# A table sets the order of score, maximum and projection work within each step of a causal attention kernel

### What does this kernel compute?

```python
qkv = jnp.einsum('bne,fe->bnf', xn, w_qkv)
q, k, v = jnp.split(qkv, 3, axis=-1)
q = to_heads(q) * d ** (-0.5); k = to_heads(k); v = to_heads(v)
sim = jnp.einsum('bhqd,bhkd->bhqk', q, k)
sim = jnp.where(causal_mask, neg, sim)
attn = jax.nn.softmax(sim, axis=-1)
out = jnp.einsum('bhqk,bhkd->bhqd', attn, v)
x = _layernorm(x + out)
```

### What was edited?

From block 2 on (step 10) a string of 534 letters gives each step a pattern of seven numbers: units between the two scores, units behind the second score, whether the last of these is relayed, units behind av, whether the first of these is relayed, the place of the projections (0 ahead of the scores, 1 between them, 2 ahead of av, 3 behind av, 4 at the end), and whether turns go ahead of the late units. The letter `a`, which stands 255 times, is two units in the order of before. The kinds of operations and their shapes stay; which units are relayed from block 2 on is set by the table alone. The ring banks are assigned by the same function as before, from the new order.

```diff
--- before.py
+++ after.py
@@ -57,6 +57,30 @@
 COPIED = ("norm", "qk", "v", "maxT", "acc", "acc_copy")
 INTRO_QK = 2
 SCALE_LEAD, NORM_LEAD = 4, 2
+
+
+
+
+
+PATTERNS = {
+    "a": (0, 1, 0, 1, 1, 2, 0), "b": (0, 1, 0, 1, 0, 2, 0), "c": (0, 0, 0, 0, 0, 2, 0), "d": (1, 0, 0, 0, 0, 2,
+    0), "e": (0, 1, 0, 0, 0, 2, 0), "f": (1, 2, 0, 0, 0, 1, 0), "g": (0, 2, 1, 1, 1, 2, 0), "h": (0, 2, 0, 1, 1,
+    2, 0), "i": (0, 2, 0, 0, 0, 2, 0), "j": (1, 1, 0, 1, 1, 2, 0), "k": (0, 1, 0, 2, 0, 2, 0), "l": (1, 2, 0, 1,
+    1, 1, 0), "m": (1, 1, 0, 0, 0, 2, 0), "n": (1, 2, 1, 1, 1, 1, 0), "o": (1, 2, 0, 1, 1, 2, 0), "p": (1, 2, 1,
+    1, 1, 2, 0), "q": (0, 2, 1, 1, 0, 2, 0), "r": (1, 2, 0, 2, 0, 1, 0), "s": (1, 2, 1, 0, 0, 1, 0), "t": (0, 1,
+    0, 2, 1, 2, 0), "u": (1, 1, 0, 1, 1, 0, 0), "v": (1, 2, 0, 0, 0, 2, 0), "w": (0, 2, 0, 1, 0, 2, 0), "x": (0,
+    2, 0, 2, 1, 2, 0), "y": (1, 1, 0, 1, 0, 0, 0), "z": (0, 2, 0, 2, 0, 4, 0), "A": (0, 2, 1, 1, 1, 0, 0), "B":
+    (0, 1, 0, 1, 1, 1, 0), "C": (0, 1, 0, 1, 1, 0, 0), "D": (1, 1, 0, 1, 1, 1, 0), "E": (0, 2, 0, 2, 0, 2, 0),
+    "F": (0, 2, 0, 0, 0, 1, 0), "G": (1, 0, 0, 1, 1, 2, 0)}
+
+ORDER = (
+    "wsxnejgkytdobubnbshagaazkehimpaaAkBqnejaitfkdmpempabjahCbDbfagaaEuadabjimpaahaahaakaaqfbfaabfrdjioaa"
+    "aaaklabaabaaiabahablaaaaadhadbaababmabbfaaaeaadvaabagaaahabaadlaaaaaaaeaaaagaaaadagaaaabbfbaaaaaaiaa"
+    "abjdabaaabagaaaaaaaabfbfaaaebrdjioaaaaaklabaabaaiabahabfabbnecledabaqfkcabbfaaabnedeaabagaaaaaqnecFa"
+    "aaaaaaaagaaabknemeaaaaabbfbaaaaaaeGabladabaaabagaaaaaaaabfbfaedbfrdjioaaaaaklabaabaaiabahablaaaaadha"
+    "dbaababmabbfaaaeaadvaabagaaahabaadlaaaaaaaeaaaagaaaadagaaaabbfbaaaaaaiaaabjdabaaabagaaaaaaaaaagaejai"
+    "mccccccccccccccccccccccccccccccccc")
+ORDERED = 2
 
 
 def steps_of(B):
@@ -131,7 +155,12 @@
                 last.setdefault(START[B] - MAX_AHEAD + 2, []).append(("out", B - 2))
         after.setdefault(START[NB - 1] + 1, []).append(("acc", NB - 2))
         last.setdefault(START[NB - 1] + 2, []).append(("out", NB - 2))
+        self.marked = set()
+        done = sum(len(items) for items in per_step[:START[ORDERED]]) + len(maxima_of(0)) + INTRO_UNITS
         for s, (B, t) in enumerate(STEPS):
+            if s >= START[ORDERED]:
+                done = self.ordered_step(s, done, after, turns, last)
+                continue
             self.ops += [("score", s, 0), ("score", s, 1)]
             units = []
             for item in per_step[s]:
@@ -146,19 +175,60 @@
             elif s > 0 and t < steps_of(B) - 1:
                 self.ops.append(("av", s - 1))
             self.ops += units[half:] + turns.get(s, []) + last.get(s, [])
-            if (B, t) == (NB - 1, 4):
-                self.ops += [("x1",), ("test",)]
+        assert done == len(self.items)
         self.ops += [("x1_turn",), ("av", len(STEPS) - 2), ("av", len(STEPS) - 1), ("acc_copy", NB - 1),
                      ("first", 0), ("acc", NB - 1), ("out", NB - 1)]
         self.ops += [("first", n) for n in range(1, FIRST)]
         self.relays()
         self.count()
 
+    def ordered_step(self, s, done, after, turns, last):
+
+        def unit(copied):
+            nonlocal done
+            item = self.items[done]
+            done += 1
+            if copied:
+                self.marked.add(item)
+            self.ops.append(("unit",) + item)
+            if item[1] == len(maxima_of(item[0])) - 1:
+                self.ops.append(("rowmax", item[0]))
+
+        B, t = STEPS[s]
+        between, behind, last_copied, late, first_copied, place, early = PATTERNS[ORDER[s - START[ORDERED]]]
+        placed = [after.get(s, []) if place == n else [] for n in range(5)]
+        turned = turns.get(s, [])
+        self.ops += placed[0] + [("score", s, 0)]
+        for _ in range(between):
+            unit(False)
+        self.ops += placed[1] + [("score", s, 1)]
+        for n in range(behind):
+            unit(last_copied and n == behind - 1)
+        self.ops += placed[2]
+        if t == 0:
+            self.ops += [("av", s - 2), ("av", s - 1), ("acc_copy", B - 1)]
+        elif t < steps_of(B) - 1:
+            self.ops.append(("av", s - 1))
+        self.ops += placed[3] + (turned if early else [])
+        for n in range(late):
+            unit(first_copied and n == 0)
+        self.ops += placed[4] + ([] if early else turned) + last.get(s, [])
+        if (B, t) == (NB - 1, 4):
+            self.ops += [("x1",), ("test",)]
+        return done
+
     def relays(self):
 
 
         self.relay, after = {}, False
         for op in self.ops:
+            if op[1:] in self.marked and op[0] == "unit":
+                self.relay[op[1:]] = len(self.relay)
+                continue
+            if op[0] == "score" and op[1] >= START[ORDERED]:
+                after = None
+            if after is None:
+                continue
             if op[0] == "score" or op[0] in COPIED:
                 after = False
             if op[0] == "av":
```

### What did one profiled run look like?

How to read it: one execution, slowest core, us unless ns; L and a number is a source line. 1 busy time by engine, 2 the same in 40 slices (tenths; PEclk the granted TensorE clock), 3 DMA queues, 4 the chain that set the end, 5 groups by cost and what they waited for, 6 DMA issues and landing times. The chain is left out here.

```text
span 2264.9 us, 40406 instructions
## 1 busy us (share of the span) xinstructions
PE 2239.1 (99%) x15338; PEld 1244.2 (55%) x15338; DVE 1730.9 (76%) x3684; ACT 1623.4 (72%) x3087; POOL 228.3 (10%) x365
## 2 busy tenths in 40 slices
PE   8999999999999999999999999999999999999998
PEld 4444444444444445444444444443588888888887
DVE  8898998888999897888989898996535444544543
ACT  4677888899999898989989999999623433332332
POOL 3211110011110102111010211001100000000000
PEclk9999999999999999999999999999999999999999
DMA  3100001100000200000020000205500000000000
GB/s 103 34 24 17 4 20 41 38 20 20 20 20 1 59 20 20 20 20 20 1 57 20 20 20 20 78 1 168 186 10 17 3 19 19 11 9 19 16 4 20
DMA packets 72292, 70.17 MB, mean 31 GB/s; under 512 B 41632, under 2 KB 51744, under 8 KB 70688
## 3 DMA queue, kind: packets, MB, share of 16 engines
q1 hardware_dynamic: 67392, 56.03, 9.3%
q0 software_dynamic: 4704, 11.53, 1.7%
HBM read 28.20 MB, written 4.19 MB: 14 GB/s over the span
## 5 line engine op out<-in xcount | busy, mean ns | idle before, releaser
L741 ACT ACTIVATE PR<-bank 128x512 f32<-128x512 f32 (+1 forms) x2176 | 1092.6, 594 | 66.2 <-PE bank L1076 65.6
L831 DVE TENSOR_REDUCE pm<-bank 128x1 f32<-128x512 f32 x1422 | 920.3, 684 | 129.4 <-PE bank L1050 110.2
L1093 PE MATMUL bank<-PR,V 128*17 128x512 f32 (+3 forms) x4608 | 553.3, 562 | 0.5 <-POOL PR L623 0.4
L1491 PE MATMUL bank<-e_hid,e_h_sb 128*128 128x512 f32 x2048 | 466.2, 389 | 0.0
L1071 PE MATMUL bank<-MR,ones 64*128 64x512 bf16 (+3 forms) x2304 | 438.2, 369 | 1.2 <-DVE pm L834 0.7
L1491 PEld LDWEIGHTS bank<-e_hid,e_h_sb 128*128 128x128 f32 x2048 | 383.8, 188 | 81.2 <-DVE e_hid L1361 1.4
L1313 ACT ACTIVATE e_tmp<-bank,scales 128x512 f32<-128x512 f32 x128 | 88.3, 690 | 322.9 <-PE bank L1491 322.7
L726 ACT ACTIVATE mx_sb<-bank 128x512 f32<-128x512 f32 x370 | 221.3, 598 | 60.2 <-PE bank L1050 53.8
L834 DVE CUSTOM_DVE_ANT_0 bank<-bank,below 128x256 f32<-128x256 f32 (+3 forms) x512 | 239.8, 512 | 29.7 <-PE bank L1050 28.3
L1071 PEld LDWEIGHTS bank<-MR,ones 64*128 64x128 bf16 x2304 | 117.6, 93 | 250.9 <-issue 102.8
L826 DVE TENSOR_REDUCE pm<-mx_sb 128x1 f32<-128x512 f32 x370 | 250.0, 676 | 0.9 <-ACT mx_sb L726 0.8
(11 more groups left out here) (140 smaller groups left out, 1757.1 us busy)
## 6 DMA issues: line engine op xcount, KB each, us to landing
xnT<-in_h_dram SPq DMA_DIRECT2D x8, 1024.0 KB, 6.1
KA<-qk_hi SPq DMA_DIRECT2D x88, 64.0 KB, 2.2
KA<-qk_lo SPq DMA_DIRECT2D x88, 64.0 KB, 2.2
QX<-qk_hi SPq DMA_DIRECT2D x80, 64.0 KB, 2.2
QX<-qk_lo SPq DMA_DIRECT2D x80, 64.0 KB, 2.2
xres<-in_x_dram SPq DMA_DIRECT2D x8, 512.0 KB, 8.1
e_h_sb<-in_h_dram POOLq DMA_DIRECT2D x2, 2048.0 KB, 11.2
e_h_sb<-in_h_dram POOLq DMA_DIRECT2D x1, 4096.0 KB, 23.7
```

The lines of the kernel that those rows point to most:

```text
L741: act.activation(PR[:, s % NPB, h, off:QB], ring_bank("score", s, h)[:, off:QB], ACT.Exp).then_inc(exp_done, 1)
L831: dve.reduce_max(pm[:, B % 2, i, a, p, 1 + c:2 + c], bank[:, :], AX.X).then_inc(mx_done, 1)
L1093: last = pe.matmul(ACC[32 * h:32 * h + VW, q:QB], V[:, v_tile(B, tile), GH * (B // NJ % 2) + h, :], PR[:, s % NPB, h, at:at + QB - q], sta ...
L1491: last = pe.matmul(RING[(4 + n) % NR][:, :], w[:, c, P * o:P * (o + 1)], hid[:, (T + layer) % 2, part, c, :], start=(c == 0 and part == 0) ...
```

### How fast was the old version?

| | us |
|---|---|
| median of 3 runs | 2267.01 (2266.77 to 2267.15) |
| profiled execution | 2266.53, span 2264.9 |
| PE busy over the span | 2239.1 (99%) |
| DVE busy over the span | 1730.9 (76%) |
| ACT busy over the span | 1623.4 (72%) |
| PE, DVE, ACT busy in 400 to 600 us | 199.62, 179.69, 181.31 |
| PE, DVE, ACT busy in 1400 to 1550 us | 149.19, 133.41, 141.10 |

### Faster or slower?

The edit saved 1.6% of the run time.

The changed kernel takes 2231.79 us (median of 4 runs, 2231.43 to 2232.14) beside 2267.08 us for the kernel before: a ratio of 0.9844, with an interval from 0.9832 to 0.9857, so 35 us less. The profiled execution has a span of 2229.9 us beside 2264.9 us.

The account below looks back on a forecast made before the run. The prediction took TensorE, busy 99% of the span, to bound the kernel. Of 40 us of bank waits (0.25 us in about 160 uneven steps) 11 us would go: 2267 - 11 = 2256 us, between 2243 and 2269.

Parts of the forecast that it names:

- TensorE bounds the attention steps: Where the change acts, TensorE was said to be busy 99% of the span, going from start to start without a gap.
- the time hides in stretched matmuls: From block 2 on, the time to be had was said to be waiting for ring banks, hidden in stretched matmul records.
- The split of work between scalar and vector engine: Claimed to barely move: about 359 units from block 2 on are relayed, near the 370 of before.
- A unit between the scores helps: Claimed to give the vector engine work earlier and spread the demand for banks; a bit over a quarter of waits go, 11 us.
- the term of the sum for the waits that go: In uneven steps, a bit over a quarter of 40 us of bank waits was expected to go: 11 us.
- uneven steps: About 160 steps, each estimated to hold 0.25 us of waiting for a ring bank, 40 us in all.
- The price: Waiting per uneven step, some 0.25 us, read where a block turns: score 0.55 instead of 0.46, second unit 0.52 instead of 0.35.
- The share: The part of the 40 us of waits expected to go: a bit over a quarter, 11 us.
- nothing is slack: In a common step of 2.59 us, scalar and vector engine were said to fill nearly the same 2.6 us as TensorE.
- bring nothing: The 255 of 534 steps in which the table keeps the old order were said to give no gain.
- The way to the other side: 94 units between scores each delay the second score's exponents 0.35 us; if 0.15 stays, 14 us more, 2281 us; slower 0.18.

### Why the forecast had the direction right and the size wrong

The main cause of the gain: the table moves 42 of the maximum units (two score matmuls whose banks the vector engine reduces) into the 45 steps that also hold a projection. In 42 of these steps it puts the projection between the two scores, and in 40 of them one unit beside it. The projection keeps TensorE at work for 1.9 to 2.0 us with a single bank, while the scalar and vector engines empty the others. In those 45 steps TensorE takes 224.0 us instead of 221.2 in spite of the 42 extra units, and all other steps, now with fewer units, take 1261.8 us instead of 1299.3. Moving the projections back ahead of the value product, and nothing else, gave 2264.23 us beside the changed kernel's 2231.79: 32 of the 35 us hang on that place. They hang on the unit there as well: with the projections left between the scores and every unit put behind the second score it took 2267.88 us. The counts without the order gave 2267.14 us, the old counts with a unit and the projection between the scores 2256.59 us, and the table's counts together with its order in these 45 steps, with the old order in all others, 2241.86 us.

What was right:

- TensorE bounds the attention steps, and the time hides in stretched matmuls as waits for a bank of the ring. By distances from start to start, waits for banks were 55 us before and 29 us after. Taking one of the seven banks away cost 120 us.
- Steps that had two units and keep them in the old order bring next to nothing: 204 such steps took 2.60 us before and 2.59 after.
- The split of work between scalar and vector engine matters little: with the old relay rule the changed kernel took 2235.33 us, 3.5 us more.
- A unit between the scores helps. This place is cheap where the second score follows at once: typically 0.24 us there, beside 0.34 next to the value product. Ahead of a projection it took 0.33 us, so in the steps with a projection the worth of the place is in the banks and not in the unit's own time.

The step that failed is the term of the sum for the waits that go. The forecast put the waits at 0.25 us in each of about 160 uneven steps, 40 us, and said that a bit over a quarter of them would go, 11 us. By the trace they were 55 us, and 27 us went, one half. The price was near: 0.23 us in each step that was not a plain step of two units or of none, but there were 222 of those. The share came from nowhere: no row said how many waits a new order could remove. The forecast took its price at the turns of blocks, which stayed rough; the largest share of the waits sat in the 93 plain three-unit steps, at 3.09 us each, and the table left only 44 of them. Some 8 of the 35 us are not waits by this count. Cheaper places for the units are little of that: with each operation at the quickest tenth of its kind beside the same neighbours, the steps come to 1405 us before and 1403 us after. So most of the 8 us is probably waiting that the count misses, but that was not shown.

Two sentences of the forecast hid where the waits could go. One was that "nothing is slack". It was read from a common step, in which three engines all have 2.6 us of work. In a step with a projection the trace of the kernel before shows the vector engine idle for 1.93 us:

```profile
912.72 0.57 DVE L834 CUSTOM_DVE_ANT_0 bank<-bank,below 128x384 f32<-128x384 f32 x1 [1.93 <-PE bank L1050]
```

Over the 45 steps with a projection it was idle 1.73 us a step, 78 us in all, beside 0.13 us in a plain two-unit step; in the changed kernel it is 0.96 us, 43 us in all. That slack is where the 42 units went. It looked worthless since TensorE and not the vector engine sets the time. But a unit done there is one less in a three-unit step, where TensorE does wait. The forecast has no term for this, and none for moving the projection. The other sentence was that the 255 steps with the old order "bring nothing": 29 of them had three units before and now have two, and these alone became 17 us shorter.

The way to the other side that the forecast named, that the 94 units between the scores hold up the second score's exponents and cost 14 us, was wrong: putting all of them behind the second score made the kernel 36 us slower (2267.88 us). That the direction was right rests on the right idea, that a unit between the scores spreads the demand for banks; the 11 us were a guess.

Which engine returns the banks late has no single answer. In the kernel before, 46.9 us of the waits end with an exponent of the scalar engine. Exponents over half the columns removed 23 us from it, reductions over half the columns 11 us, both together 46 us, more than the sum. Between the two kernels 35 us lie at full width; with one reader shortened 27 or 31 us stayed, with both 12.5 us. So the order matters because either reader can hold the next bank, whose turn is fixed when the plan is made. The last 12.5 us are about what the remaining waits differ by (some 23 us before, 10 to 12 us after); why they remain with quick readers was not tried.

### What carries over to other kernels?

Where one engine feeds two readers through a small rotation of banks, lay out the order by how many banks are asked for in a stretch, not by engine totals: put a long operation that takes one bank in the middle of the run of short ones that take many, and move deferrable work to its side. Such a change has two parts, what goes into the step and where it stands, and each alone may measure as little or nothing (0 and 10 us here, 25 together), so test the pair before dropping either. And a step whose order stays may still have changed in what it holds: compare the counts before calling it untouched. To see what there is to gain on a matmul engine that reads 99% busy, take distances from start to start and compare them with the same operation where nothing held it up.

### What did the runs show of the hardware?

- A matmul held up by its bank started 0.05 us at the least, and typically 0.05 to 0.06 us, after the end of the exponent or reduction that held it, in both kernels.
- A unit of two matmuls over 512 columns, on one half of the rows each, took 0.23 to 0.24 us between scores or units, but 0.34 us next to the value product, which uses all rows. A score straight ahead of the value product took 0.55 us instead of 0.46, but one straight behind it 0.46. The Trainium skill, "TensorE: Matmul & The Clock Gate", section "The mechanism", says that weight loads overlap with running matmuls only when they go to other row groups. By that rule an operation next to a product over all rows should be dearer; this trace agrees with the 0.10 us of the units, but not with the score behind the value product, which lost nothing, and no run here isolated the cause.
- Halving the columns took 595 to 393 ns for an exponent and 684 to 421 ns for a reduction: by an estimate from these two widths (twice the shorter, less the longer) some 190 and 160 ns of each do not depend on the columns.
- One bank of seven was worth 120 us, 5.3% of the kernel, with the work unchanged.
